# Four transformer-like stages on one core: FP4 rounding constants from one AND+OR pass, one joint exp/ln table at the top, a new order of the work, and four matrix products that nobody reads

## The chip, the cores and the metric

The kernel runs on one core of a Trainium2 chip. A core has five engines that run side by side and wait for each other through semaphores: TensorE (PE, matrix products, with its weight loads shown apart as PEld), VectorE (DVE), ScalarE (ACT), GpSimd (POOL) and SyncE (SP), whose queue issues the DMAs. The time is device microseconds (us) of one launch, the median of several runs; less is better. The profile is of one execution, and its span runs from its first to its last instruction. TensorE's clock has two levels, 1.2 and 2.4 GHz; the profile gives the granted clock as a share of the full one, so 0.50 is the lower level.

## The reference, cut to what matters

x has 8 samples of 512 tokens with 128 features, all in float32. Four stages follow, each as `x = x + layernorm(stage(layernorm(x)))`:

```python
# 1: four blocks of linear attention with a GELU feed-forward of width 512
Q = elu(x @ Wq + bq) + 1;  K = elu(x @ Wk + bk) + 1;  v = x @ Wv + bv
V = Q * sum_s(K * v) / (Q * sum_s(K) + 1e-6)
x = ln(gelu(gelu(V @ Wo + bo)) + x);  x = ln(gelu(gelu(x @ W1 + b1) @ W2 + b2) + x)
# 2: layernorm, int-quantised fc1 with SiLU, fc2, halved and added to the input
# 3: gated linear recurrence over the tokens: a = exp(8 r logsigmoid(lambd)), h = a * h_before + b
# 4: FP4 feed-forward, width 352: gate and up products, silu(gate) * up, down product
def fp4_quant_dequant(x):                       # in blocks of 16 along the last axis
    scale = max(max(abs(xb)) / 6, 1e-12);  xn = xb / scale
    return GRID[searchsorted(MID, abs(xn))] * sign(xn) * scale     # GRID 0 .5 1 1.5 2 3 4 6
```

In the FP4 stage the input (512 x 128 for each sample), the hidden values (512 x 352 for each sample) and the three weight matrices are each rounded to that grid and multiplied back by their scales. In the range of a power of two the grid's step is fixed: 0.5 below 2, 1 from 2 to 4, 2 from 4 to 6. Adding a large constant to a float and subtracting it again rounds to such a step; the constant depends on the exponent of xn alone.

## The kernel before

Everything lies in the on-chip memory; only the 8 samples, the weights and the 8 results cross the DMA queues. A tile holds one sample as 128 partitions by 512 columns, in two forms: tokens on the partitions (`res`) or features on the partitions (`xT`), and TensorE turns one into the other by products with a unit matrix (`turn`, L927). Each engine has one instruction list, written out by hand as a sequence of calls with a sample number: `gelu_a(3)` is the first GELU of step 3. The order within an engine is what that list says; between engines there are only semaphore waits.

The first part of the program is the attention stage: 32 steps (8 samples by 4 blocks), laid out as a software pipeline in which `slot(t)` issues two steps at a time. The start is written out without `slot`. There each engine waits for one sample's chain: products `q`, `k`, `v` (L945, L950, L955), ACT's `relu_q`, `exp_q`, `relu_k`, `exp_k`, `log_z` (Ln, L569) and `exp_z` (Exp, L574), which make the divisor, DVE's `z_side` (L1382), product `wo_` (L962), ACT's two GELUs (L581, L586), POOL's `sum1` (L316), the turn `in1`, DVE's statistics `stats1` (L1388) and `norm1` (L1397), and the turn `out1`. ACT holds one table of functions at a time. `exp_table` (L619) and `gelu_table` (L623) ask for a table by name; where none is asked for, a load is put in ahead of the function that needs it. The first `exp_table` stands behind `gelu_b(1)`.

The second part takes the 8 samples through the stages 2 to 4, in a staggered order in which several samples are under way at once. Its order, and the PSUM bank of every product (tables `B_A` to `B_V`), are written out as well. It overlaps the last attention steps: `stats2b(31)` (L1405) and `norm2b(31)` on DVE close the attention, and what stands around them in the lists belongs to samples 0 to 2 of the second part. For some passes the list picks the engine: `lift`, `rescale`, `center`, `copy` and squares for a mean of squares exist on two or three engines.

The FP4 stage of sample n: `peak_x`, `divide_x` (the largest of each block, its inverse, xn), `exponent` (L1594: the exponent bits, by one AND), `magic_x` (L1615: max with 1, times 1.5 * 2^22: the rounding constant), `round_x_` (L1619, add it), `lift_x` (subtract it; DVE L1625 or POOL L481), `rescale_x` (times the scale; DVE L1634 or POOL L490), a turn, a copy, the products `gate_up`, SiLU on ACT, `gated` (L1648), and the same for the hidden values on tiles of 128 x 1408: `peak_h` (L1655), `scales_h`, `invert_h` (L1662), `divide_h` (L1589), `exponent_h` (L1594), `magic_h` (ACT L844 for samples 1 to 6, DVE L1680 for 0 and 7), `round_h` (L1685), `lift_h` (DVE L1692 for 0, 3, 4, 7; POOL L498 for 1, 2, 5, 6), `rescale_h` (DVE L1699 for 2, 5, 6, 7; POOL L505 for 0, 1, 3, 4), three turns, copies, the product `down_o` (L1169), a mean of squares, POOL's inverse root `inv_o`, and `add_o` (L1270) into the result. `quant_weight` makes the same passes over the weights, in 10 steps each for two groups, between the attention steps. `restore_res` (L451) is a POOL pass over 128 x 512 that the result of a sample also waits for.

Of the kernel before, what the change touches and what calls it, by code (L numbers as in the profile page):

```python
# [28 lines left out]
MAGIC1, MAGIC0 = 0.71875 * 2 ** 22, 1.25 * 2 ** 22  # L29
# [22 lines left out]
B_T = ((0, 7, 5), (1, 3, 2), (6, 7, 5), (0, 7, 6), (1, 2, 6), (3, 1, 3), (6, 1, 6), (1, 4, 1))
B_O = (1, 4, 3, 5, 4, 3, 6, 1)
B_W = (4, 1, 7)
B_V = 4


def sandwich(nc, x, wa, wo, w1, w2, vb, wri, vecs, q1, q2, s1, s2, wgu, wd, out):
    with ExitStack() as ctx:
# [209 lines left out]
        def _(pool):  # L269
# [238 lines left out]
            sum2(17); sum1(21); inv1(20); inv1(21); inv2(17); center_res(0); round1(20); sum2(18); round1(21)  # L508
            center_res(1); weight(0); center_res(4); inv2(18); sum1(22); sum2(19); sum1(23); inv1(22); inv1(23)
            inv2(19); round1(22); sum2(20); round1(23); weight(1); center_res(3); weight(2); weight(3); weight(4)  # L510
            center_res(2); inv2(20); sum1(24); sum1(25); inv1(24); sum2(21); inv1(25); inv2(21); round1(24)
            round1(25); center_res(6); sum2(22); inv2(22); sum1(26); sum1(27); sum2(23); inv1(26); inv1(27)
# [1313 lines left out]
```

## Time and profile before

| | us |
|---|---|
| median of 3 runs (lowest, highest) | 648.63 (647.33, 649.62) |
| the profiled execution's own time | 650.39 |
| its span | 648.6 |
| PE busy in the span | 577.9 (89%) |
| DVE busy | 538.7 (83%) |
| ACT busy | 532.1 (82%) |
| POOL busy | 411.4 (63%) |

A busy share over the whole span mixes stages with different limits. It is to be read by stretches: a stretch in which one engine's busy time is nearly its length is bound by that engine. A row of the timeline is start, duration, engine, line, operation, out<-in, and, in brackets, how long the engine stood idle before it and who ended the wait. A row of the chain of waits is start, length, and what ended last there. A group row has count, busy us and mean ns of one.

### The profile page before, as it was taken

The page shows a single profiled execution, that of the slowest core. Times are in us where ns is not written, and L with a number is a line of the kernel's source. Part 1 is how long each engine was busy: PE and PEld are TensorE (multiplying, and loading weights), DVE is VectorE, ACT ScalarE, POOL GpSimd, SP SyncE. Part 2 cuts the span into 40 slices and gives each one's busy share as a digit, 9 for nine tenths or more (in the row PEclk, how much of TensorE's full clock was granted, in tenths as well). Part 3 has the DMA queues.
Part 4 walks back from the last instruction along what each step waited for, and adds up shares of the span by engine and source line. Part 5 has one row for each costly group of instructions (what it writes and reads, how often), then busy time and mean ns, then how long its engine had stood idle before and what let it go on. Part 6 is the DMA issues. An engine that isn't in the chain of part 4 may idle for free.

```text
span 648.6 us, 8583 instructions
## 1 busy us (share of the span) xinstructions
PE 577.9 (89%) x2315; PEld 352.1 (54%) x2315; DVE 538.7 (83%) x1650; ACT 532.1 (82%) x1060; POOL 411.4 (63%) x468
## 2 busy tenths in 40 slices
PE   4679999999999999899999999999986897668764
PEld 2336656655655665555565666565544455356553
DVE  7595878778678778988878888789999999999993
ACT  3979898899889889989999976879888869966521
POOL 6344554643754654868655577787769796685582
PEclk9789999999999999999999999999997999879976
DMA  9200000000000010000000000000000000000002
GB/s 267 64 1 2 1 6 15 1 29 1 0 22 0 2 30 0 1 6 0 2 0 2 0 2 2 0 2 0 2 1 2 0 1 1 0 18 18 16 18 65
DMA packets 13103, 9.63 MB, mean 15 GB/s; under 512 B 960, under 2 KB 11648, under 8 KB 13056
## 3 DMA queue, kind: packets, MB, share of 16 engines
q1 hardware_dynamic: 13056, 9.09, 4.8%
q8 instruction: 19, 0.31, 0.2%
q14 instruction: 28, 0.23, 0.1%
HBM read 6.99 MB, written 2.10 MB: 14 GB/s over the span
## 4 chain that ended last, share of the span: by engine, by line
PE 44%; DVE 28%; ACT 15%; issue 6%; POOL 5%; DMA 1%; POOLq 0%; SPq 0%; DVEq 0%; ACTq 0%
PE bank L990 11%; PE bank L927 6%; PE bank L945 4%; PE bank L962 4%; DVE res L1270 3%; PE bank L955 3%; PE bank L979 3%; PE bank L981 3%; PE bank L980 3%; ACT L619 3%; PE bank L1086 2%; ACT rT L590 2%; PE bank L950 2%; DVE amax L1655 2%; DVE qx L1589 2%
## 5 line engine op out<-in xcount | busy, mean ns | idle before, releaser
L979 PE MATMUL bank<-x1h,w1h 128*128 128x512 f32 x128 | 84.8, 662 | 2.8 <-DVE x1l L1421 1.7
L333 POOL TENSOR_SCALAR ve<-mv 128x4 f32<-128x4 f32 x32 | 16.3, 508 | 96.8 <-DVE mv L1408 96.5
L990 PE MATMUL bank<-rT,iT 128*128 128x512 f32 x128 | 65.4, 592 | 0.0
L990 PE MATMUL bank<-hS,iT 128*128 128x512 f32 x128 | 65.4, 592 | 0.0
L1388 DVE BATCH_NORM_STATS2 st<-bank 128x6 f32<-128x128 f32 x128 | 28.4, 284 | 33.3 <-PE bank L927 33.3
L590 ACT ACTIVATE hS<-bank,vb_sb 128x512 f32<-128x512 f32 x64 | 43.9, 688 | 14.6 <-PE bank L981 14.4
L1149 PE MATMUL bank<-wguT,xT 128*128 128x352 f32 x128 | 44.8, 486 | 11.5 <-DVE rT L1648 9.4
L981 PE MATMUL bank<-x1h,w1l 128*128 128x512 f32 x128 | 50.4, 394 | 0.0
L980 PE MATMUL bank<-x1l,w1h 128*128 128x512 f32 x128 | 50.4, 394 | 0.0
L590 ACT ACTIVATE rT<-bank,vb_sb 128x512 f32<-128x512 f32 x64 | 44.1, 689 | 3.7 <-PE bank L981 3.6
L1149 PEld LDWEIGHTS bank<-wguT,xT 128*128 128x128 f32 x128 | 24.1, 201 | 27.9 <-issue 14.1
L979 PEld LDWEIGHTS bank<-x1h,w1h 128*128 128x128 f32 x128 | 24.2, 189 | 27.2 <-issue 13.7
L962 PE MATMUL bank<-vT,iT 128*128 128x512 f32 x64 | 34.9, 627 | 4.0 <-DVE vT L1382 3.9
L334 POOL TENSOR_TENSOR rs<-ve,nhalf 128x4 f32<-128x4 f32 x32 | 35.9, 1122 | 2.7
L927 PEld LDWEIGHTS bank<-ident,rT 128*128 128x128 f32 x192 | 24.1, 143 | 22.6 <-issue 20.8
L1086 PE MATMUL bank<-hT,w1f 128*128 128x512 f32 x64 | 34.0, 613 | 2.1 <-ACT sg L836 1.6
L945 PE MATMUL bank<-xT,iT 128*128 128x512 f32 x64 | 34.6, 624 | 1.1 <-ACT xT L543 0.8
L328 POOL TENSOR_TENSOR rs<-ve,nhalf 128x4 f32<-128x4 f32 x32 | 33.8, 1055 | 2.7
L950 PE MATMUL bank<-xT,iT 128*128 128x512 f32 x64 | 34.7, 627 | 0.8 <-ACT x1T L600 0.3
L955 PE MATMUL bank<-xT,iT 128*128 128x512 f32 x64 | 32.9, 596 | 1.4 <-DVE att L1359 1.4
L980 PEld LDWEIGHTS bank<-x1l,w1h 128*128 128x128 f32 x128 | 24.4, 190 | 17.6 <-issue 17.5
L1414 DVE TENSOR_SCALAR n<-bank,mv,rs 128x128 f32<-128x128 f32 x64 | 21.9, 403 | 14.1 <-POOL rs L334 14.0
(272 smaller groups left out, 1870.9 us busy)
## 6 DMA issues: line engine op xcount, KB each, us to landing
res<-in_x SPq DMA_DIRECT2D x8, 256.0 KB, 5.2
iT<-in_w SPq DMA_DIRECT2D x8, 256.0 KB, 2.8
out_x<-res SPq DMA_DIRECT2D x8, 256.0 KB, 2.3
iT<-in_wa SPq DMA_DIRECT2D x4, 193.5 KB, 3.1
q_sb<-in_q SPq DMA_DIRECT2D x2, 256.0 KB, 4.4
s_sb<-in_s SPq DMA_DIRECT2D x2, 256.0 KB, 5.3
iT<-in_wo SPq DMA_DIRECT2D x4, 64.0 KB, 2.0
wgu_sb<-in_wgu SPq DMA_DIRECT2D x2, 128.0 KB, 4.6
```

The lines of the kernel that those rows point to most:

```text
L590: act.activation(hq4[c][:], bank[c % 2][:], ACT.Gelu_apprx_tanh, bias=vec(n, V_B1 + c))\
L927: last = pe.transpose(dst[:, c * P:(c + 1) * P], src[:, c * P:(c + 1) * P], ident[:])
L945: pe.matmul(bank[4 + n % 2 * 2][:], was[n // NB % 2][:, 0:P], row(xT, n % NB), start=True, stop=True)\
L950: pe.matmul(bank[5 + n % 2 * 2][:], was[n // NB % 2][:, P:2 * P], row(xT, n % NB), start=True, stop=True)\
L955: pe.matmul(bank[4 + n % 2 * 2][:], was[n // NB % 2][:, 2 * P:3 * P], row(xT, n % NB), start=True, stop=True)\
L962: pe.matmul(bank[5 + n % 2 * 2][:], wos, row(vT, n % NB), start=True, stop=True).then_inc(s["wo_done"], 1)
L979: pe.matmul(bank[c % 2][:], hi, x1h[n % 2][:], start=True, stop=False)
L980: pe.matmul(bank[c % 2][:], hi, x1l[n % 2][:], start=False, stop=False)
L981: pe.matmul(bank[c % 2][:], lo, x1h[n % 2][:], start=False, stop=True).then_inc(s["h_done"], 1)
L990: mm = pe.matmul(bank[2][:], w2s[n // NB % 2][:, c * P:(c + 1) * P], hq4[c][:], start=(c == 0), stop=(c == K - 1))
L1086: pe.matmul(bank[B_F[n][k]][:], w1f[:, k * P:(k + 1) * P], hT[n % 2][:], start=True, stop=True)\
L1149: last = pe.matmul(bank[(B_G, B_U)[g][n][c]][:, 0:INNER], row(xT, n)[:, c * P:(c + 1) * P], wguT[:, g, :], start=True, stop=True)
```

## The change

Five things change.

**The constant by one pass.** `exponent` and the multiplication behind it go. One DVE pass over the bits takes an AND with 0x40800000 and an OR with 0x0B400000. For xn from 2 to 4 that gives 1.5 * 2^23, from 4 to 8 it gives 1.5 * 2^24, and below 2 a tiny number. The larger of this and 1.5 * 2^22 is taken where the constant is used: `round` and `lift` become scalar_tensor_tensor passes (max, then add; max, then subtract). They run on DVE for all samples; ACT's `magic_h` and POOL's `lift_x` and `lift_h` are gone, and with them the constant tile `magic0`. `quant_weight` has 9 steps a group.

**The table.** `exp_table(0)` (a table that holds Exp and Ln) stands first on ACT.

**Products that nobody reads.** `keep_warm` issues one product of the unit matrix with a sample behind `k(1)`, and three behind `in1(1)`, into bank 0.

**The order.** The lists of all four engines from about step 20 on, and the bank tables, are others. Engines change with it: on POOL `rescale_h` runs for samples 0 to 6 and `rescale_x` for 1 to 7, so DVE keeps one of each; `copy_q` comes to DVE twice, `copy_z` twice more, `copy_e` and `scale_h` twice less; `stats_a` is on DVE for 7 samples, not 2.

```diff
-MAGIC1, MAGIC0 = 0.71875 * 2 ** 22, 1.25 * 2 ** 22
+CLASS, MAGIC, LEAST = 0x40800000, 0x0B400000, 1.5 * 2 ** 22
...
-B_A = (6, 4, 6, 7, 5, 1, 0, 7)
+B_A = (4, 4, 6, 7, 0, 1, 0, 3)
...
-            copy_in(0); relu_q(0); exp_q(0); copy_in(1); relu_k(0); exp_k(0); relu_q(1); copy_in(2); exp_q(1)
+            exp_table(0); copy_in(0); relu_q(0); exp_q(0); copy_in(1); relu_k(0); exp_k(0); relu_q(1); copy_in(2)
...
+            def keep_warm(times):
+
+                for _ in range(times):
+                    pe.matmul(bank[0][:], ident[:], row(xT, 0), start=True, stop=True)
...
-            turn_in(0); q(0); turn_in(1); k(0); turn_in(2); q(1); turn_in(3); k(1); v(0); v(1); q(2); wo_(0); wo_(1)
+            turn_in(0); q(0); turn_in(1); k(0); turn_in(2); q(1); turn_in(3); k(1); keep_warm(1); v(0); v(1); q(2)
+            wo_(0); wo_(1); turn_in(4); turn_in(5); in1(0); q(3); in1(1); keep_warm(3); out1(0); out1(1); k(2); k(3)
...
+            def lift(dst, m, x):
+
+                return dve.scalar_tensor_tensor(out=dst, in0=m, scalar=LEAST, in1=x, op0=ALU.max, op1=ALU.add)
+
+            def lower(dst, m, x):
+
+                return dve.scalar_tensor_tensor(out=dst, in0=m, scalar=LEAST, in1=x, op0=ALU.max, op1=ALU.subtract,
+                                                reverse1=True)
...
-            def exponent(m, x):
-
-                return dve.tensor_scalar(m.bitcast(I32), x.bitcast(I32), 0x7F800000, None, ALU.bitwise_and)
+            def magic(m, x):
+
+                return dve.tensor_scalar(m.bitcast(I32), x.bitcast(I32), CLASS, MAGIC, ALU.bitwise_and, ALU.bitwise_or)
...
-                step(exponent(qmx[p], qxx[p][:]))
-                step(dve.tensor_scalar(qmx[p], qmx[p], 1.0, 1.5 * 2 ** 22, ALU.max, ALU.mult))
+                step(magic(qmx[p], qxx[p][:]))
...
-                dve.tensor_tensor(qx[p][:], qx[p][:], qm[p], ALU.add).then_inc(s["qh_done"], 1)
+                lift(qx[p][:], qm[p], qx[p][:]).then_inc(s["qh_done"], 1)
```

The order at three places. Line numbers of the changed kernel are its own.

ACT at the start, from the Exp of k of step 1 (`exp_k(1)`) to the first GELU (`gelu_a(0)`, into a1), before:

```order
L563 ACTIVATE att<-att 128x512
L569 ACT_TABLE_LOAD
L569 ACTIVATE att<-att,eps_col,ksum 128x512
L574 ACT_TABLE_LOAD
L574 ACTIVATE att<-att 128x512
L569 ACT_TABLE_LOAD
L569 ACTIVATE att<-att,eps_col,ksum 128x512
L574 ACT_TABLE_LOAD
L574 ACTIVATE att<-att 128x512
L623 ACT_TABLE_LOAD
L581 ACTIVATE a1<-bank5,vb_sb 128x512
```

and now:

```order
L547 ACTIVATE att<-att 128x512
L553 ACTIVATE att<-att,eps_col,ksum 128x512
L558 ACTIVATE att<-att 128x512
L553 ACTIVATE att<-att,eps_col,ksum 128x512
L558 ACTIVATE att<-att 128x512
L607 ACT_TABLE_LOAD
L565 ACTIVATE a1<-bank5,vb_sb 128x512
```

The four loads ahead of the two Ln and the two Exp are gone; the load by name ahead of the GELU stays. One load stands at the head of either list.

PE at the start, from the turn ahead of `k(1)` to `v(0)` and around `in1(1)`, before:

```order
L927 MATMUL bank3<-ident,hT1 128x128 x4
L950 MATMUL bank7<-xT,iT 128x512
L955 MATMUL bank4<-xT,iT 128x512
...
L945 MATMUL bank6<-xT,iT 128x512
L927 MATMUL bank7<-ident,cp1 128x128 x4
L927 MATMUL bank5<-ident,n1 128x128 x4
```

and now:

```order
L903 MATMUL bank3<-ident,hT1 128x128 x4
L926 MATMUL bank7<-xT,iT 128x512
L984 MATMUL bank0<-xT,ident 128x512
L931 MATMUL bank4<-xT,iT 128x512
...
L921 MATMUL bank6<-xT,iT 128x512
L903 MATMUL bank7<-ident,cp1 128x128 x4
L984 MATMUL bank0<-xT,ident 128x512 x3
L903 MATMUL bank5<-ident,n1 128x128 x4
```

One product into bank 0 stands ahead of `v(0)` (bank 4), and three stand between the turn `in1(1)` (bank 7 from cp1) and the turn `out1(0)` (bank 5 from n1).

DVE at the end, from `peak_h(7)` (TENSOR_REDUCE) to the first `add_o` behind the sample's last pass, before:

```order
L1655 TENSOR_REDUCE amax<-rT 128x88
L1580 TENSOR_SCALAR scl1<-amax 128x88
L1699 TENSOR_TENSOR rT<-qx0,scl0 128x1408
L1662 RECIPROCAL sinv<-scl1 128x88
L1589 SCALAR_TENSOR_TENSOR qx1<-rT,sinv 128x1408
L1594 TENSOR_SCALAR vT<-qx1 128x1408
L1680 TENSOR_SCALAR vT<-vT 128x1408
L1685 TENSOR_TENSOR qx1<-qx1,vT 128x1408
L1692 TENSOR_TENSOR qx1<-qx1,vT 128x1408
L1699 TENSOR_TENSOR rT<-qx1,scl1 128x1408
L1270 SCALAR_TENSOR_TENSOR res<-bank4,rs_o,res 128x128 x4
```

and now:

```order
L1642 TENSOR_REDUCE amax<-rT 128x88
L1559 TENSOR_SCALAR scl1<-amax 128x88
L1649 RECIPROCAL sinv<-scl1 128x88
L1577 SCALAR_TENSOR_TENSOR qx1<-rT,sinv 128x1408
L1582 TENSOR_SCALAR vT<-qx1 128x1408
L1568 SCALAR_TENSOR_TENSOR qx1<-vT,qx1 128x1408
L1572 SCALAR_TENSOR_TENSOR qx1<-vT,qx1 128x1408
L1679 TENSOR_TENSOR rT<-qx1,scl1 128x1408
L1251 SCALAR_TENSOR_TENSOR res<-bank0,rs_o,res 128x128 x4
```

`rescale_h(6)` (rT from qx0) has left the stretch for POOL, one of the two passes that made the constant is gone, and six `add_o`, not four, stand behind `rescale_h(7)` (one of them is shown).

## Rows read from the trace of the kernel before

**Rows 1.** Stretches: length, busy PE PEld DVE ACT POOL, clock, DMA share, GB/s.

```profile
46.00:255.00 209.00, 208.05 (x788) 123.06 (x787) 159.66 (x574) 192.22 (x290) 109.08 (x126) 1.00 0.03 8
255.00:440.00 185.00, 181.86 (x732) 108.90 (x731) 154.23 (x572) 161.98 (x295) 131.97 (x163) 1.00 0.00 1
440.00:632.00 192.00, 152.59 (x684) 99.06 (x682) 185.29 (x348) 143.92 (x424) 143.54 (x131) 0.94 0.02 6
632.00:648.60 16.60, 7.34 (x36) 6.47 (x36) 5.83 (x17) 2.93 (x11) 3.86 (x5) 0.67 0.22 63
```

**Rows 2.** Timeline of the start: ACT's Ln of step 0, DVE's `z_side(1)`.

```profile
18.51 1.28 ACT L569 ACT_TABLE_LOAD   x1
19.81 0.81 ACT L569 ACTIVATE att<-att,eps_col,ksum 128x512 f32<-128x512 f32 x1
...
26.66 0.75 DVE L1382 SCALAR_TENSOR_TENSOR vT<-att,kv 128x512 f32<-128x512 f32 x1 [2.65 <-ACT att L574]
```

**Rows 3.** The chain of waits in the start, in order of time.

```profile
27.47 2.07 PE bank L962 x2
29.54 2.56 PE bank L927 x12
32.10 1.69 PE bank L945 x2
```

**Rows 4.** A stretch of 2 us in the start, columns as in rows 1.

```profile
24.00:26.00 2.00, 1.54 (x2) 0.00 (x0) 0.02 (x2) 1.97 (x2) 0.00 (x0) 0.50 0.00 0
```

**Rows 5.** Timeline of the start on PE: the turn `out1(0)`.

```profile
37.21 1.11 PE L927 MATMUL bank<-ident,n 128*128 128x128 f32 x4 [2.98 <-DVE n L1397]
```

**Rows 6.** Timeline of PE around `in2(31)`, the turn of the first row.

```profile
425.23 0.60 PE L927 MATMUL bank<-ident,rT 128*128 128x128 f32 x4
425.67 1.02 PE L1086 MATMUL bank<-hT,w1f 128*128 128x512 f32 x2
426.53 3.60 PE L1095 MATMUL bank<-att,w2f 128*128 128x512 f32 x8
429.96 1.02 PE L1086 MATMUL bank<-hT,w1f 128*128 128x512 f32 x2
```

**Rows 7.** Groups of DVE by line and form: count, busy us, mean ns.

```profile
L1685 DVE TENSOR_TENSOR qx<-qx,qm 128x1408 f32<-128x1408 f32 x4 | 6.5, 1619 | 0.1
L1594 DVE TENSOR_SCALAR qm<-qx 128x1408 int32<-128x1408 int32 x4 | 3.5, 878 | 0.0
L1615 DVE TENSOR_SCALAR q_sb<-q_sb 128x512 f32<-128x512 f32 x8 | 3.4, 427 | 0.3
L1619 DVE TENSOR_TENSOR a<-a,q_sb 128x512 f32<-128x512 f32 x4 | 2.7, 685 | 0.1
L1535 DVE COPY xT<-bank 128x512 f32<-128x512 f32 x3 | 2.0, 669 | 0.0
...
L1270 DVE SCALAR_TENSOR_TENSOR res<-bank,rs_o,res 128x128 f32<-128x128 f32 x32 | 8.8, 340 | 8.8 <-POOL rs_o L394 8.8
```

**Rows 8.** Groups of ACT and POOL by line and form.

```profile
L844 ACT ACTIVATE qm<-qm,magic 128x1408 f32<-128x1408 f32 x3 | 4.4, 1471 | 1.3 <-DVE qm L1594 1.3
...
L498 POOL TENSOR_TENSOR qx<-qx,qm 128x1408 f32<-128x1408 f32 x2 | 6.3, 3170 | 6.1 <-DVE qx L1685 6.1
L505 POOL TENSOR_TENSOR rT<-qx,scl 128x1408 f32<-128x1408 f32 x4 | 10.7, 2672 | 0.0
```

**Rows 9.** Timeline of DVE: a pass of two tensors and a number, `gate_x(3)`.

```profile
482.67 0.69 DVE L1539 SCALAR_TENSOR_TENSOR vT<-vT,xT 128x512 f32<-128x512 f32 x1
```

**Rows 10.** Timeline of DVE and POOL at the end of sample 7.

```profile
626.29 0.89 DVE L1680 TENSOR_SCALAR vT<-vT 128x1408 f32<-128x1408 f32 x1
...
628.02 4.10 POOL L451 TENSOR_TENSOR res<-res,nmu 128x512 f32<-128x512 f32 x2
...
628.88 2.34 DVE L1692 TENSOR_TENSOR qx<-qx,vT 128x1408 f32<-128x1408 f32 x1
...
631.26 2.35 DVE L1699 TENSOR_TENSOR rT<-qx,scl 128x1408 f32<-128x1408 f32 x1
```

More of the change, by code:

```diff
@@ L506, in rescale_h @@
                     .then_inc(s["hq_done"], 1)
[L508 to L512, printed above, removed]
@@ L1784, in _ @@
-            lift_h(7, hs_done=7); rescale_h(7); add_o(4, res_whole=3); add_o(5, res_whole=6); add_o(6, res_whole=7)
-            add_o(7, res_whole=8)
+            v_side(25); stats2b(20); z_side(25); rest1(23); norm2b(20); quant_weight(9); stats1(24); stats1(25)
+            quant_weight(10); norm1(24); stats2b(21); quant_weight(11); norm1(25); norm2b(21); q_round(26); rest1(24)
+            q_side(26); q_round(27); k_side(26); q_side(27); k_side(27); v_side(26); z_side(26); v_side(27)
+            z_side(27); stats2b(22); quant_weight(12); rest1(25); norm2b(22); quant_weight(13); stats1(26)
@@ new lines, in _ @@
+            scale_h(2, hT_ready=2); stats_d(0); stats_a(5); add_d(0); add_a(5, res_centered=7); copy_z(1, zT_ready=1)
+            center_w(); stats_a(6); stats2b(31); add_z(1); stats_d(1); gate_x(0); norm2b(31); add_d(1)
+            stats_2(1, sq2_done=1); copy_z(2); drive(0); scan(0); add_z(2); add_a(6, res_centered=6); stats_d(2)
+            stats_s(0); add_d(2); add_s(0); stats_3(0); copy_z(3); scale_h(5, hT_ready=5); stats_a(7); gate_x(1)
+            add_z(3); copy_e(2, xT_ready=2); peak_x(0); divide_x(0); magic_x(0); round_x_(0); lift_x(0); rescale_x(0)
@@ new lines, in _ @@
+            drive(6); scan(6); divide_h(2); divide_x(4); add_s(5); magic_x(4); add_o(0, res_whole=1); magic_h(2)
+            round_x_(4); gated(3, 0); round_h(2); lift_x(4); add_s(6); peak_x(5); lift_h(2); divide_x(5); gate_x(7)
+            magic_x(5); gated(3, 1); drive(7); round_x_(5); scan(7); lift_x(5); gated(3, 2); gated(3, 3); peak_x(6)
+            peak_h(3); divide_x(6); scales_h(3); add_s(7); invert_h(3); gated(4, 0); magic_x(6); gated(4, 1)
+            divide_h(3); gated(4, 2); magic_h(3); gated(4, 3); round_h(3); round_x_(6); lift_h(3)
@@ new lines, in _ @@
+            add_o(1, res_whole=2); peak_h(4); peak_x(7); scales_h(4); lift_x(6); divide_x(7); invert_h(4)
+            gated(5, 0); divide_h(4); magic_x(7); magic_h(4); round_x_(7); round_h(4); gated(5, 1); lift_h(4)
+            gated(5, 2); gated(5, 3); peak_h(5); scales_h(5); invert_h(5); divide_h(5); lift_x(7); magic_h(5)
+            gated(6, 0); gated(6, 1); round_h(5); lift_h(5); gated(6, 2); gated(6, 3); peak_h(6); scales_h(6)
+            invert_h(6); divide_h(6); gated(7, 0); magic_h(6); round_h(6); gated(7, 1); lift_h(6); gated(7, 2)
@@ L1788 @@
+            gated(7, 3); peak_h(7); scales_h(7); invert_h(7); divide_h(7); magic_h(7); round_h(7); lift_h(7)
+            rescale_h(7, hq_done=7); add_o(2, res_whole=3); add_o(3, res_whole=4); add_o(4, res_whole=5)
+            add_o(5, res_whole=6); add_o(6, res_whole=7); add_o(7, res_whole=8)
 def kernel(**inputs):
```

462 lines of the change are left out of this document (210 added, 252 removed).

## Prediction

> **What bounds the kernel now.** I read the busy time by stretches first. From 46 to 255 us PE is busy for 208.05 of 209.00 us, from 255 to 440 for 181.86 of 185; from 440 to 632 DVE is busy for 185.29 of 192, and in the last 16.6 us nobody is busy for even half of it [rows 1]. So there are four regimes: a start up to 46 us in which one sample's chain of waits decides, a part bound by PE, a part bound by DVE, and a drain. A microsecond saved counts only where it is saved on the bound of its regime. The chain of waits says what ends last in the start: ACT (table loads, Ln, Exp), then DVE's `z_side`, then PE's products [rows 2, 3]. In the start PE runs at the lower clock: the stretch from 24 to 26 us was granted 0.50 [rows 4], two products of `wo_` took 2.07 us there [rows 3] where two of the same size take 1.02 later [rows 6], and the turn `out1(0)` took 1.11 us [rows 5] against 0.60 [rows 6].
>
> **The sum, part by part.** It is made against the profiled execution, 650.39 us (a span of 648.6 and 1.79 around it). That one lies 1.76 above the median of 648.63, and I take this off at the end.
>
> *The table, −5.1.* The load ahead of the first Ln takes 1.28 us, and the Ln itself 0.81 behind it [rows 2]. The lists show that two Ln and two Exp in a row each have such a load, and that all four go; the load at the head only takes the place of one that stood ahead of the first Exp, when ACT waits for the first sample anyway. What waits for the last of these Exp is `z_side(1)`, idle for 2.65 us until ACT's L574 was done [rows 2], and behind it `wo_(1)` is on the chain [rows 3]. So 4 × 1.28 = 5.1 us come off the chain, and nothing else stands ready to be late instead: PE and DVE both idle there. Is the saving passed on? At 46 us the program becomes PE-bound with the same list up to about step 19, so PE begins its full stretch earlier and stays earlier; I count all of it. The least it could be is 2.65, if something else took over as soon as `z_side`'s own wait is used up.
>
> By the Trainium skill, "ScalarE: Activation LUTs", section "What ACT_TABLE_LOAD costs", a switch also drains for about 1.38 us, 2.66 in all, so four would give back 10.6 and an estimate from that page would put the time 5.5 us lower. The trace speaks against a hidden drain behind the load: the load starts at 18.51, and the Ln starts at 19.81, 1.30 later [rows 2].
>
> *The four unread products, −1.7.* They read a sample that is already there and write bank 0, so they wait for nothing new. Three at the full clock take 3 × 0.86 = 2.6 us (products of this size start 0.86 apart: 425.67 to 426.53 [rows 6]), and the place where they stand was idle for 2.98 us [rows 5]. One ahead of `v(0)` is hidden, as `v(0)`'s reader on DVE stands behind the work on `k(1)`. What they may bring is PE at its full clock in the chain: 2.07 + 2.56 + 1.69 = 6.32 us of the chain are PE at 0.50 [rows 3], and with `out1(0)` some 7.4 [rows 5]; half of that, 3.7, is the most there is to gain. The least is a loss: three products at 0.50 take 5.2 us, 2.2 more than the idle time. With four loads gone PE also idles less between the products than it did. But in PE's place ACT's GELUs and POOL's sums would partly end last, so I take about half of the gain, 1.7.
>
> *The part bound by PE, 0.* The same products run; that DVE, ACT or POOL do them in another order costs nothing while PE is busy for 99% of it [rows 1]. If that cover went, each microsecond that PE idles would count in full.
>
> *The last part, −2.2.* It is bound by DVE, and begins when the attention ends: with `in2(31)`, `stats2b(31)` and `norm2b(31)`. Ahead of `in2(31)` PE now has more work of the second part: two `fc1` (1.72), one `fc2` (from 426.53 to 429.96, 3.43) and four small turns (two of 0.44 as from 425.23 to 425.67, two of about 0.33): +6.7 [rows 6]. Of DVE's own work, 3.4 us less stand between `stats2b(31)` and `norm2b(31)`, since those instructions now lie elsewhere in the list; so `norm2b(31)` comes 3.3 later, measured from the end of the start. From there to `rescale_h(7)` I count DVE's instructions in the two lists:
> - one pass of 0.427 less for each of 8 inputs, −3.4 [rows 7], and DVE's own two `magic_h` less, 2 × 0.89, −1.8 [rows 10];
> - three `rescale_h` and two `rescale_x` go to POOL: 3 × 1.62 + 2 × 0.69, −6.3 [rows 7];
> - four `lift_h` and four `lift_x` come from POOL: 4 × 1.62 + 4 × 0.69, +9.2 [rows 7];
> - three copies more, 3 × 0.67, +2.0 [rows 7]; about three and a half passes like `gate_x` (0.69 each [rows 9]) are done earlier, −2.4; two `add_o`, each four instructions of 0.34 [rows 7], stand behind `rescale_h(7)` now, −2.7.
>
> That is −5.4, and with +3.3 gives about −2.2. The two `add_o` cost nothing behind: DVE waits 15 us for the last product there [rows 1].
>
> No row shows a pass with AND and OR together, nor `round` as a scalar_tensor_tensor on 1408 columns. The nearest: an AND alone takes 0.878 [rows 7], a pass with two float operations 0.89 [rows 10], a pass of two tensors and a number on 512 columns 0.69 [rows 9] against 0.685 for two tensors alone [rows 7]. By these the new forms cost what the old did, 0 more; that is the value I take. If the second operation did make a pass slower, the nearest row of a slow pass is 2.35 in place of 1.62 [rows 7, 10], 1.45 times as long; on 16 passes of 1.62 and 16 of 0.69 that is +16, and the last rival bounds it higher still. A gain is excluded below a few tenths, since the forms do not move less data.
>
> The Trainium skill has a rule against this change: "Vector Engine (DVE) Microarchitecture Reference", section "Points that are easy to get wrong", says that a scalar_tensor_tensor on two sources in SBUF that are not bf16 runs at half throughput. The last rival below is that case; the 0.69 against 0.685 contradicts it.
>
> *Two engines side by side, −2.3.* While POOL works on a large pass, DVE's passes are longer: 2.34 and 2.35 us beside POOL's 4.10 [rows 10] where the group mean is 1.62 [rows 7]. POOL loses four `lift_h` of 3.17 and four `lift_x` (by columns about 1.15), and gains three `rescale_h` of 2.67 and two `rescale_x` (about 0.97): −12.7 − 4.6 + 8.0 + 1.9 = −7.3 us [rows 8]. DVE beside POOL gets 1.62/2.35 = 0.69 of its work done, so 7.3 us less of it return 2.3. From 0 to 5 is possible, as the passes meet elsewhere. ACT loses 6 × 1.47 = 8.8 [rows 8], which is off the bound: 143.92 of 192 [rows 1].
>
> *The drain, 0.* It keeps its chain of turn, copy, `down_o`, square, root, `add_o`, at a clock of 0.67 [rows 1].
>
> Sum: −5.1 − 1.7 − 2.2 − 2.3 = −11.3; 650.39 − 11.3 = 639.1, less 1.76 is **637.3 us**. I take the likeliest case from 631 to 642.
>
> **The rivals.**
> - *The last part gives nothing back.* PE's 6.7 us ahead of the attention's end count, while DVE's list is no shorter in time because its new order waits (192 − 185.3 = 6.7 us of idle now [rows 1]; as much again would be enough). For it: the order is wholly new. Against: DVE's list is so dense that a wait in it has much to stand behind. Then only start and delay remain: −5.1 − 1.7 + 3.3 = −3.5, or 645.1.
> - *The clock does not rise.* PE stays at 0.50 in the start in spite of the products, and the three delay `out1(0)`. For it: a granted 0.50 with PE busy for 1.54 of 2 us [rows 4], so being busy alone did not raise it. Against: the chain with fewer loads has shorter pauses. Then +1.7 + 2.2: 641.2.
> - *More is gained*, by the full 3.7 of the clock, 5 of the meetings with POOL and 3 of DVE's idle time: −16 or so, about 632 and below.
> - *Slower: POOL's `rescale_h` becomes the wait.* Seven samples now pass through it, and each is 2.67 [rows 8] in which the sample's three turns, `down_o` and `add_o` wait; if DVE has nothing of another sample to do, the whole pass is idle time. All seven give 18.7, and −11.3 + 18.7 = +7.4 or 656.0; it decides from 11.3/2.67, from five of the seven on. Against: four of them run there now, and POOL is busy for 143.5 of 192 [rows 1].
> - *Slower: the new form runs at half rate.* By columns a pass of two tensors costs (1.619 − 0.685)/896 = 1.04 ns a column [rows 7]; doubled, that is +1.47 on 16 passes and +0.53 on 16: +32, so about 669.
>
> **How the numbers follow.** Forecast 0.68, the last part gives nothing back 0.14, the clock stays low 0.08, more is gained 0.04, POOL as the wait 0.04, half rate 0.02. The range for 8 in 10 runs from 630 to 645. What a measurement of this kernel can tell from no change is 0.3%, 1.95 us. The first four cases lie below 646.7 but for the upper tail of the second, of which I give 0.03 to no change and 0.02 to slower; with the last two that leaves 0.89 faster, 0.03 the same, 0.08 slower.
>
> **What would show it.** `z_side(1)` starts about 5 us earlier, with no load between ACT's Ln and Exp; if it starts less than 4 earlier, the first step is wrong. PE's chain products there take 1.0 and not 2.07, and `out1(0)` 0.6 and not 1.11; otherwise the second is. PE is still busy for 99% in a stretch of some 200 us that begins about 7 earlier. The group of `round` on 1408 columns stays near 1.62 and the AND and OR pass near 0.88. DVE stays busy for 96% from the attention's end to `rescale_h(7)`; if it idles for 10 us or more there, behind POOL or PE, the last part was misjudged. The prediction is wrong if the time is above 645, above all if the start shows its gain and the end has lost it.

## The result, and the profile after

| | before | after |
|---|---|---|
| median (lowest, highest), us | 648.45 (647.33, 649.62) | 632.67 (631.67, 633.33) |
| ratio, 95% interval | | 0.9755 [0.9733, 0.9778] |
| profiled execution's own time, span | 650.39, 648.6 | 633.33, 631.5 |
| DVE, POOL busy in the span | 538.7, 411.4 | 527.0, 385.7 |

The change makes the kernel 15.8 us faster, 2.4%; the forecast was 11.3. The time lies in the stated range, but in part by luck: the start gave 3.7 us less than the sum had for it, and the passes beside POOL gave some 8 us more, as the trace shows. Busy time by stretches of the kernel after, to be held against [rows 1] (length, busy PE, PEld, DVE, ACT, POOL, granted clock, DMA share, GB/s):

```profile
43.00:252.00 209.00, 208.15 (x787) 123.12 (x787) 159.38 (x573) 192.03 (x289) 109.63 (x125) 1.00 0.03 8
252.00:437.00 185.00, 181.66 (x730) 108.86 (x729) 151.92 (x582) 160.80 (x285) 132.02 (x164) 1.00 0.00 1
437.00:615.00 178.00, 149.78 (x688) 96.69 (x686) 171.95 (x337) 136.62 (x417) 110.22 (x116) 0.93 0.01 4
615.00:631.50 16.50, 7.38 (x36) 6.54 (x36) 8.11 (x26) 3.84 (x19) 11.10 (x13) 0.69 0.34 96
```

The regimes are the same; the one bound by DVE, cut here at round numbers, is 14 us shorter (16.9 from event to event, below). To see where time is gained and lost on the way, one takes events that both kernels have. POOL's second root of the start (norm1(1), the 2nd of its line), the 21st of that line, and the last root of the attention (norm2b(31)), before:

```profile
36.05 1.04 POOL L328 TENSOR_TENSOR rs<-ve,nhalf 128x4 f32<-128x4 f32 x1
...
261.75 1.04 POOL L328 TENSOR_TENSOR rs<-ve,nhalf 128x4 f32<-128x4 f32 x1
...
431.69 1.04 POOL L334 TENSOR_TENSOR rs<-ve,nhalf 128x4 f32<-128x4 f32 x1
```

and after:

```profile
32.99 1.04 POOL L328 TENSOR_TENSOR rs<-ve,nhalf 128x4 f32<-128x4 f32 x1
...
259.01 1.04 POOL L328 TENSOR_TENSOR rs<-ve,nhalf 128x4 f32<-128x4 f32 x1
...
431.93 1.04 POOL L334 TENSOR_TENSOR rs<-ve,nhalf 128x4 f32<-128x4 f32 x1
```

So the start gives 3.06 us, the PE-bound part keeps 2.74 of it, and at the end of the attention the changed kernel is 0.24 us *behind*: it has done more of the second part by then. (b_both below, with nearly the same start and the old order, has this last root at 428.81 us.) All the rest, 17 us, is gained between there and `rescale_h(7)`, which ended at 633.61 [rows 10] and now ends at 616.67. The drain behind it lasts 15.0 us before and 14.8 after.

**The start after.** Timeline of DVE, POOL and PE:

```profile
22.16 0.75 DVE L1361 SCALAR_TENSOR_TENSOR vT<-att,kv 128x512 f32<-128x512 f32 x1
22.83 4.22 DVE L1243 TENSOR_SCALAR hT<-res,mv,rstd 128x128 f32<-128x128 f32 x8
...
24.39 1.29 POOL L316 TENSOR_TENSOR r<-a,xT 128x512 f32<-128x512 f32 x1 [5.00 <-ACT a L570]
...
27.10 0.87 PE L903 MATMUL bank<-ident,hT 128*128 128x128 f32 x4 [2.45 <-DVE hT L1243]
27.77 1.06 PE L903 MATMUL bank<-ident,r 128*128 128x128 f32 x4
28.62 1.92 PE L921 MATMUL bank<-xT,iT 128*128 128x512 f32 x2
```

and of before:

```profile
27.33 2.13 DVE L1262 TENSOR_SCALAR hT<-res,mv,rstd 128x128 f32<-128x128 f32 x8
...
29.37 1.27 POOL L316 TENSOR_TENSOR r<-a,xT 128x512 f32<-128x512 f32 x1 [10.24 <-ACT a L586]
```

`z_side(1)` (L1361) starts at 22.16, 4.5 us earlier than in [rows 2], and has lost its wait. But the eight instructions of `norm_in(4)` and `norm_in(5)` behind it now take 4.22 us where they took 2.13: ACT's GELUs come earlier too, so POOL's `sum1` now runs beside them. The turn of sample 5 waits for them, and `in1(0)` (27.77) stands behind that turn on PE. PE's clock has fallen by then, to 0.50 from 28 to 30 us, so that `q(3)` (28.62) takes 1.92 us where two products of its size take 1.02 [rows 6]. That is the stall that took the place of the table loads.

**The last part after.** The stretch from norm2b(31)'s root to `rescale_h(7)`, columns as above, before and then after:

```profile
433.00:633.60 200.60, 159.59 (x711) 102.92 (x709) 193.67 (x380) 150.69 (x442) 150.89 (x142) 0.94 0.02 6
```

```profile
433.00:616.70 183.70, 153.78 (x697) 98.54 (x696) 177.46 (x354) 140.53 (x422) 115.46 (x122) 0.93 0.01 4
```

It is 16.9 us shorter: DVE's busy time falls by 16.2, its idle time from 6.9 to 6.2. Groups of DVE there, before:

```profile
L1589 DVE SCALAR_TENSOR_TENSOR qx<-rT,sinv 128x1408 f32<-128x1408 f32 x8 | 15.4, 1928 | 0.2
L1270 DVE SCALAR_TENSOR_TENSOR res<-s_sb,rs_d,res 128x128 f32<-128x128 f32 x28 | 10.3, 426 | 0.9 <-POOL rs_d L394 0.8
L1553 DVE TENSOR_TENSOR_SCAN cp<-iT 128x512 f32<-128x512 f32 x4 | 6.3, 1577 | 0.1
```

and after:

```profile
L1577 DVE SCALAR_TENSOR_TENSOR qx<-rT,sinv 128x1408 f32<-128x1408 f32 x8 | 12.9, 1617 | 0.1
L1251 DVE SCALAR_TENSOR_TENSOR res<-s_sb,rs_d,res 128x128 f32<-128x128 f32 x28 | 7.9, 345 | 0.5 <-POOL rs_d L393 0.5
L1568 DVE SCALAR_TENSOR_TENSOR qx<-vT,qx 128x1408 f32<-128x1408 f32 x4 | 6.5, 1617 | 0.0
L1532 DVE TENSOR_TENSOR_SCAN cp<-iT 128x512 f32<-128x512 f32 x4 | 4.9, 1217 | 0.1
L1582 DVE TENSOR_SCALAR vT<-qx 128x1408 int32<-128x1408 int32 x4 | 3.5, 886 | 0.0
```

Passes that the change does not touch got shorter: `divide_h` from 1.928 to 1.617 (8 of them, 2.5 us), `add_d` from 0.426 to 0.345 (28, 2.3), a scan from 1.577 to 1.217 (4, 1.4). If each DVE pass is set against the shortest of its line and form, the passes there are longer by 22.1 us in all before and by 11.5 after. So of the 16.2 us about 10.6 are passes that are not held up any more, and what is left, 5.6, is less work. Other groupings of the forms give 9 to 12 for the first and so 4 to 7 for the second. The new forms cost what the old did: `round_h` as a scalar_tensor_tensor 1.617, the AND and OR pass 0.886.

### The profile page after: what moved, and what is told of

Read it like the earlier page. It is cut to its first block, busy times and chain, and to the rows that moved or that the text cites. A ratio compares the mean times of both kernels' runs of the same rounds, so it can differ in the third digit from the quotient of the medians.

```text
span 631.5 us, 8573 instructions
## 1 busy us (share of the span) xinstructions
PE 575.1 (91%) x2323; PEld 349.5 (55%) x2323; DVE 527.0 (83%) x1657; ACT 519.0 (82%) x1046; POOL 385.7 (61%) x461
## 4 chain that ended last, share of the span: by engine, by line
PE 59%; DVE 23%; POOL 6%; ACT 6%; issue 4%; DMA 1%; POOLq 0%; SPq 0%; DVEq 0%; ACTq 0%
PE bank L966 14%; PE bank L903 8%; PE bank L955 4%; PE bank L921 4%; PE bank L957 4%; PE bank L956 4%; PE bank L938 4%; PE bank L1067 3%; PE bank L931 3%; PE bank L926 3%; PE bank L1076 3%; PE bank L1046 2%; DVE res L1251 2%; DVE qx L1568 2%; DVE rT L1635 1%
## 5 line engine op out<-in xcount | busy, mean ns | idle before, releaser
L333 POOL TENSOR_SCALAR ve<-mv 128x4 f32<-128x4 f32 x32 | 19.5, 610 | 100.7 <-DVE mv L1387 100.3
L1130 PE MATMUL bank<-wguT,xT 128*128 128x352 f32 x128 | 49.7, 525 | 11.7 <-ACT xT L811 7.4
L1130 PEld LDWEIGHTS bank<-wguT,xT 128*128 128x128 f32 x128 | 26.0, 219 | 27.5 <-ACT xT L811 8.9
L328 POOL TENSOR_TENSOR rs<-ve,nhalf 128x4 f32<-128x4 f32 x32 | 34.2, 1069 | 2.7
L1393 DVE TENSOR_SCALAR n<-bank,mv,rs 128x128 f32<-128x128 f32 x64 | 21.9, 403 | 16.2 <-POOL rs L334 16.1
L334 POOL TENSOR_TENSOR rs<-ve,nhalf 128x4 f32<-128x4 f32 x32 | 33.5, 1046 | 2.7
L956 PEld LDWEIGHTS bank<-x1l,w1h 128*128 128x128 f32 x128 | 24.4, 191 | 17.2 <-issue 16.9
L938 PE MATMUL bank<-vT,iT 128*128 128x512 f32 x64 | 32.9, 595 | 0.4 <-DVE vT L1361 0.3
```

The lines of the kernel that those rows point to most:

```text
L328: pool.tensor_tensor(rs1[:, n % 2, :], ve1[:, n % 2, :], nhalf[:], ALU.pow).then_inc(s["rs1_ready"], 1)
L938: pe.matmul(bank[5 + n % 2 * 2][:], wos, row(vT, n % NB), start=True, stop=True).then_inc(s["wo_done"], 1)
L956: pe.matmul(bank[c % 2][:], hi, x1l[n % 2][:], start=False, stop=False)
L1130: last = pe.matmul(bank[(B_G, B_U)[g][n][c]][:, 0:INNER], row(xT, n)[:, c * P:(c + 1) * P], wguT[:, g, :], start=True, stop=True)
```

## The experiments

Theory A came from these rows: a DVE pass and a POOL pass can shut each other out for a whole pass, the new order keeps them apart at the end, and the start runs into it. Its rivals are written into each expectation.

**b_table: the table alone, in the kernel before.**

```diff
-            copy_in(0); relu_q(0); exp_q(0); copy_in(1);
+            exp_table(0); copy_in(0); relu_q(0); exp_q(0); copy_in(1);
```

> The kernel before with the joint exp/ln table named at the head of ACT's list and nothing else. Theory A (the four loads are gone, but the time they give back meets a new wait): z_side(1) starts 4.8 us earlier than the 26.66 of before, then DVE's norm_in(4) and norm_in(5) take about 4.2 us in place of 2.13, since they now lie beside POOL's sum1 passes, and the turn in1(0) is only about 3 us earlier; the whole is 2 to 3 us faster, 645.5 to 646.5. Theory B (the prediction's first step as written): everything behind z_side(1) is 5.1 earlier and stays so, 643.4.

Measured: 646.50 against 649.34 before, 0.9951 [0.9932, 0.9970], 2.8 us. Timeline of DVE:

```profile
21.77 0.75 DVE L1382 SCALAR_TENSOR_TENSOR vT<-att,kv 128x512 f32<-128x512 f32 x1
22.44 4.33 DVE L1262 TENSOR_SCALAR hT<-res,mv,rstd 128x128 f32<-128x128 f32 x8
```

`z_side(1)` is 4.9 us earlier, the layer norms take 4.33. Theory A holds; the full 5.1 is excluded by the interval (it would be a ratio of 0.992).

**b_both: the table and the unread products, in the kernel before.** The edit is that of b_table and the lines on `keep_warm` of the change's diff.

> The kernel before with the table at the head and the four unread products, its order otherwise unchanged. Theory A: the start of the changed kernel in full, out1(0) near 34.15 as there, the steady part 3.1 us earlier than before, and nothing from the end: 645.4. Then about 12.7 of the change's 15.8 us lie in the order and the rounding of the last part. Theory B: 6.8 us faster, 641.7, and the last part gives about 9.

Measured: 646.82 against 649.34, 0.9957 [0.9937, 0.9977]: the products add nothing to b_table that can be told. Theory B's 641.7 is out; theory A's 645.4 lies inside the interval, near its end. Some 13 of the change's 15.8 us lie behind the start.

**a_cold: the changed kernel without the unread products.**

```diff
-k(1); keep_warm(1); v(0)
+k(1); v(0)
-in1(1); keep_warm(3); out1(0)
+in1(1); out1(0)
```

> The changed kernel without the four unread products. Theory A: the products bring TensorE's clock up for out1(0), out1(1) and k(3) alone, 0.5 to 1 us together; without them out1(0) takes 1.1 us and not 0.65 and the time is 633.2 to 633.7. Theory B (prediction): 1.7 us, 634.4. If they bring nothing, 632.7.

Measured: 632.36, 0.9735 [0.9713, 0.9757] of before: no slower than with them. Stretch of the start without the products, then with them (columns as above):

```profile
34.00:36.00 2.00, 1.68 (x8) 1.28 (x9) 1.86 (x7) 1.06 (x2) 1.57 (x4) 0.51 0.00 0
36.00:38.00 2.00, 2.00 (x5) 0.95 (x4) 2.00 (x6) 1.13 (x3) 0.40 (x1) 0.64 0.00 0
```

```profile
34.00:36.00 2.00, 1.17 (x9) 0.94 (x10) 1.86 (x7) 1.16 (x2) 1.75 (x5) 1.00 0.00 0
36.00:38.00 2.00, 1.99 (x7) 0.64 (x6) 2.00 (x6) 1.82 (x4) 0.38 (x1) 1.00 0.00 0
```

Behind the three products the clock does rise, from 0.51 to 1.00, and nothing of it shows in the time: DVE is busy for 1.86 and 2.00 of 2.00 us in either kernel. Theory B is out. Of theory A's 0.5 to 1 us the two intervals leave room for the lower end; the last sentence of the expectation fits best.

The chain that the prediction wanted to speed up lies elsewhere. Its `wo_(1)`, 2.07 us in [rows 3], takes 1.12 without any unread product:

```profile
22.66 1.12 PE L938 MATMUL bank<-vT,iT 128*128 128x512 f32 x2 [0.33 <-DVE vT L1361]
```

So there the clock is up once the table loads are gone: granted 1.00 from 22 to 26 us, where the kernel before has 0.85 and then 0.50. And the turns and `q(3)` behind it run ahead of the three products, at the lower clock with them and without (`q(3)` 1.92 and 1.91 us). The products reach `out1(0)`, 0.65 us in place of 1.01, and what stands behind it.

**a_order: the moved layer norm.** In the changed kernel:

```diff
-turn_in(4); turn_in(5); in1(0); q(3); in1(1); keep_warm(3); out1(0); out1(1); k(2)
+turn_in(4); in1(0); q(3); in1(1); keep_warm(3); out1(0); out1(1); turn_in(5); k(2)
-norm_in(4); norm_in(5); stats_in(6); stats1(0); stats1(1); q_round(2)
+norm_in(4); stats_in(6); stats1(0); stats1(1); q_round(2)
-norm1(0); norm1(1); norm_in(6)
+norm1(0); norm1(1); norm_in(5); norm_in(6)
-scale1(0); copy_in(5); scale1(1)
+scale1(0); scale1(1); copy_in(5)
```

> The changed kernel with norm_in(5) moved on DVE from ahead of stats1(0) to behind norm1(1), stats_in(6) ahead of stats1(0), turn_in(5) moved on PE behind out1(1), and copy_in(5) behind scale1(1) on ACT. Theory A: with no layer norm of DVE beside POOL's sum1, in1(0) starts near 25.7 and not 27.77, norm1(0) and out1(0) come 1 to 2 us earlier, and the steady part keeps it: 631 to 631.7. Rival (the start is set by the roots on POOL and by DVE's own work, whatever norm_in(5) does): out1(0) moves by less than 0.5 and the time stays at 632.7.

Measured: 630.31, 0.9706 [0.9692, 0.9720]. Timeline of DVE and PE:

```profile
22.58 1.11 DVE L1243 TENSOR_SCALAR hT<-res,mv,rstd 128x128 f32<-128x128 f32 x4
...
25.53 0.65 PE L903 MATMUL bank<-ident,r 128*128 128x128 f32 x4 [1.14 <-POOL r L316]
26.02 1.02 PE L921 MATMUL bank<-xT,iT 128*128 128x512 f32 x2
...
30.64 0.66 PE L903 MATMUL bank<-ident,n 128*128 128x128 f32 x4 [0.57 <-DVE n L1376]
```

`norm_in(4)` takes 1.11 again, `in1(0)` starts at 25.53 and not 27.77, `out1(0)` at 30.64 and not 34.15. That is 3.5 us, more than the 1 to 2 expected: 2.2 are there at `in1(0)`, and 1.2 come between `in1(0)` and `in1(1)`, where PE now runs at 1.00 (`q(3)` takes 1.02 us and not 1.92). This is the missing part of the table's gain.

**a_twopass: the constant by two passes again, in the new order.**

```diff
-return dve.tensor_scalar(m.bitcast(I32), x.bitcast(I32), CLASS, MAGIC, ALU.bitwise_and, ALU.bitwise_or)
+step(dve.tensor_scalar(m.bitcast(I32), x.bitcast(I32), 0x7F800000, None, ALU.bitwise_and))
+return dve.tensor_scalar(m, m, 1.0, 1.5 * 2 ** 22, ALU.max, ALU.mult)
```

> The changed kernel with its constant made by two passes again (an AND of the exponent bits, then max with 1 and a multiplication), everything else as changed. Theory A (the last part is bound by DVE, whose list is dense): 8 passes of 0.43 and 8 of 0.89 more on DVE, +10.5 us, 643. Rival (the last part is set by chains through POOL, ACT and PE that hide a pass on DVE): +0 to +4, 633 to 637.

Measured: 644.41, 0.9928 [0.9901, 0.9955]; 11.7 us above the changed kernel. The last part:

```profile
433.00:627.00 194.00, 156.20 (x696) 100.75 (x694) 186.84 (x368) 141.07 (x422) 117.09 (x122) 0.92 0.01 4
```

It is 10.3 us longer for 9.4 more of DVE: work on DVE counts in full there, and the rival is out.

**b_quant: the rounding alone, in the old order.** The new rounding functions stand in the kernel before; in its lists POOL's eight lifts go and DVE's come in, as

```diff
-round_x_(1); peak_h(0);
+round_x_(1); lift_x(1); peak_h(0);
-copy_q(2); magic_h(1, hm_done=1); silu_g(2, 0);
+copy_q(2); silu_g(2, 0);
```

> The kernel before in its own order, with the new rounding alone: one AND and OR pass, round and lift as scalar_tensor_tensor, all lifts on DVE right behind their rounds, no magic_h on ACT and no lift on POOL. Theory A (the gain of the last part is the order, which lays DVE's two-input passes and POOL's away from each other, and less work on DVE; the rounding alone puts more on DVE than it takes): DVE gets -3.4 - 1.8 + 9.2 = +4.0, so 650 to 653. Rival (the rounding itself is the gain, by the waits for ACT and POOL that go): 640 to 645.

Measured: 650.24 against 649.01, 1.0013 [0.9993, 1.0033]: no difference that can be told, at the lower edge of theory A's range; its rival is out. POOL is busy for 22 us less in the last part (150.89 to 128.89), and DVE, at 195.14, for 1.5 more. The rounding gains nothing by itself in the old order. In the new one a second pass for the constant costs its full time (a_twopass); the whole old rounding in the new order was not run, so what the order alone is worth stays open.

**b_thin and a_thin: POOL's passes made short.** In either kernel:

```diff
-pool.tensor_tensor(tok(dst), tok(row(res, n)), over(gain[:, n, :]), ALU.mult)
+pool.tensor_tensor(thin(dst), thin(row(res, n)), thin(over(gain[:, n, :]), True), ALU.mult)
```

and the same for `restore_res`; `thin` takes 4 of each 128 columns.

> The kernel before with POOL's passes over 128x512 that centre a sample and that restore it (L456 and L451 there) cut to 16 of 512 columns, so that part of the layer norms is left out; every instruction and wait stays. Theory A (DVE waits out the POOL passes that it meets, and that time is lost on the path): DVE's passes beside them were longer by 9.4 (L456) and 5.8 us (L451) in the last part, so about 15 us less in all, 634 (from 649), of which a part may be POOL's shorter chain. Rival (the meetings cost DVE time that its waits would have taken anyway): 0 to 4 us, 645 to 649.

> The changed kernel with the same POOL passes cut to 16 of 512 columns, so that part of the layer norms is left out. Theory A (the new order already keeps DVE's two-input passes away from them): DVE's passes beside them were longer by only 2.3 us in its last part, so 2 to 3.5 us less, 629.2 to 630.7. Rival (what these passes cost lies in POOL's own chain and not in meetings with DVE): as much less as in the kernel before.

Measured: b_thin 635.43 against 650.41, 0.9788 [0.9758, 0.9818], 15.0 us less. a_thin 631.34, 0.9721 [0.9697, 0.9744], where the changed kernel had 0.9755: 1.3 us by the medians, 2.2 by the ratios, with overlapping intervals, so at or below the low end of the 2 to 3.5 expected. The same POOL passes, made short, are worth 15 us in the old order and 1 to 2 in the new one. The last part of b_thin:

```profile
431.00:619.00 188.00, 156.66 (x712) 100.67 (x710) 180.21 (x382) 149.65 (x442) 128.76 (x141) 0.95 0.02 7
```

DVE has the same list as before, and 13.5 us less busy time. From norm2b(31)'s root to `rescale_h(7)` this run is 12.7 us shorter, so most of the 15.0 lies there. Its drain is 2.6 us shorter as well: `down_o(7)` takes 2.9 us in it and not the 4.7 of before, and that part says nothing about meetings.

**a_restore: four POOL passes put back beside DVE.** In the changed kernel (the four leave the drain):

```diff
-rescale_h(4); rescale_x(7); rescale_h(5); inv_o(2, SUM)
+rescale_h(4); restore_res(2); restore_res(3); rescale_x(7); rescale_h(5); restore_res(4); restore_res(5); inv_o(2, SUM)
```

> The changed kernel with four restore_res of POOL (1.04 us each) moved from the drain to between rescale_h(4), rescale_h(5) and inv_o(2), so beside DVE's passes; DVE's own work and order are the same. Theory A (a two-input pass of DVE that meets a POOL pass waits for all of it): rescale_h(7) ends 2 to 4 us later, 634.7 to 636.7. Rival (DVE is only slowed to 0.69 of its rate, and the list lets it do other things): +0.3 to +1.3. If the two engines don't disturb each other: 632.7.

Measured: 634.19, 0.9758 [0.9719, 0.9796]. By the trace the last part is 0.9 us longer, so theory A's 2 to 4 was too much, and the number alone lies in the rival's range. Which of the two acts is read from the passes. POOL and DVE there:

```profile
599.28 3.43 POOL L450 TENSOR_TENSOR res<-res,nmu 128x512 f32<-128x512 f32 x2
...
600.19 1.63 DVE L1577 SCALAR_TENSOR_TENSOR qx<-rT,sinv 128x1408 f32<-128x1408 f32 x1
```

Two passes of 1.04 take 3.43, and DVE's keeps its 1.63: here POOL came second, and POOL waited. Only one DVE pass was held up, by 0.84 (1.53 us at 590.26, where the same pass takes 0.69 in the changed kernel). A meeting costs the one that comes second.

**micro: the meeting by itself.** A program of its own: ten kinds of DVE pass, three times alone, then four times beside three of POOL's.

> Not the network: the output is left zero. DVE runs ten kinds of pass, each three times alone and then four times while POOL runs three products of 128x1408 (the form of rescale_h). Kinds in order: sum of two tensors 1408 wide, scalar_tensor_tensor 1408, two float operations on one tensor 1408, AND on int32 1408, AND and OR on int32 1408, reduction 1408 to 88, product of PSUM and SBUF 352, copy of PSUM 512, statistics of 128, layer norm of 128. Theory A (mutual exclusion): the passes with two inputs in SBUF and those with one input and simple operations meet POOL's pass and come out longer by up to a whole POOL pass of 2.6 us, or POOL's comes out longer; reduction, PSUM and statistics passes are as long as alone. Alone, scalar_tensor_tensor and the sum take 1.62, AND and AND with OR 0.88. Rival (a shared rate): each two-input pass takes 1.4 to 1.5 times as long, and the one-input ones are as alone.

Timeline of DVE (alone x3, beside POOL x4): a sum of two tensors, the AND and OR pass, a reduction, the layer norm; then POOL beside the first and beside the reduction.

```profile
12.74 4.94 DVE L264 TENSOR_TENSOR qx<-qx,qm 128x1408 f32<-128x1408 f32 x3
18.06 13.40 DVE L264 TENSOR_TENSOR qx<-qx,qm 128x1408 f32<-128x1408 f32 x4 [0.26 <-POOL nhalf L240]
...
77.83 2.75 DVE L268 TENSOR_SCALAR qm<-qx 128x1408 int32<-128x1408 int32 x3
80.97 10.57 DVE L268 TENSOR_SCALAR qm<-qx 128x1408 int32<-128x1408 int32 x4 [0.26 <-POOL nhalf L240]
91.57 4.93 DVE L270 TENSOR_REDUCE amax<-rT 128x88 f32<-128x1408 f32 x3
96.88 6.58 DVE L270 TENSOR_REDUCE amax<-rT 128x88 f32<-128x1408 f32 x4 [0.26 <-POOL nhalf L240]
...
134.52 1.11 DVE L274 TENSOR_SCALAR rT<-xT,mv,rstd 128x128 f32<-128x128 f32 x3 [6.67 <-POOL rT L242]
136.01 8.30 DVE L274 TENSOR_SCALAR rT<-xT,mv,rstd 128x128 f32<-128x128 f32 x4 [0.26 <-POOL nhalf L240]
...
18.07 11.92 POOL L242 TENSOR_TENSOR rT<-qx,scl 128x1408 f32<-128x1408 f32 x3
...
96.81 7.91 POOL L242 TENSOR_TENSOR rT<-qx,scl 128x1408 f32<-128x1408 f32 x3
```

Four sums alone would take 6.6 us, three POOL passes 7.9; beside each other DVE ends after 13.40, nearly their sum of 14.5, so they take turns. Four layer norms of 0.37 take 8.30, since three of them wait for a whole POOL pass each. The reduction keeps its 1.64 a pass, and POOL its 7.91. The scalar_tensor_tensor (13.50 for four) and the one-input passes behave like the sum; passes from PSUM and the statistics behave like the reduction. The rival of a shared rate is out.

**a_drain: the clock of the drain.** a_order with unread products of the unit matrix and a weight in the drain:

```diff
-down_o(6, t_ready=21); turn_hq(7, 0, t_ready=20);
+down_o(6, t_ready=21); hold(6); turn_hq(7, 0, t_ready=20);
-turn_hq(7, 2, t_ready=22); down_o(7, t_ready=24)
+hold(1); turn_hq(7, 2, t_ready=22); hold(2); down_o(7, t_ready=24)
```

> The changed kernel with the moved layer norm of the start (as in a_order, 630.3) and with nine unread products of 128x352 on PE in the last 15 us: six behind down_o(6), one ahead of the last turn and two ahead of down_o(7). Theory (the drain is PE's chain at the lower clock: down_o(7) takes 5.2 us where down_o of an earlier sample takes 2.9): the clock stays at 1.00 there, down_o(7) takes 2.9, and the time is about 628. Rival (the clock falls anyway, or other engines end last): 630 to 631; at worst the products delay the turns by 1 us, 631.

Measured: 630.01, 0.9697 [0.9671, 0.9723], against 0.9706 without. One stretch of a_order and of a_drain:

```profile
618.00:620.00 2.00, 2.00 (x11) 2.00 (x10) 1.90 (x8) 0.00 (x0) 1.92 (x4) 0.50 0.92 249
```

```profile
618.00:620.00 2.00, 2.00 (x14) 1.57 (x13) 2.00 (x9) 1.61 (x9) 2.00 (x3) 1.00 0.21 63
```

The clock is 1.00 there and `down_o(7)` takes 2.8 us, not 5.2, but the median gains only 0.3 us, which is within the noise. By the traces the drain behind `rescale_h(7)` is 13.5 us and not 14.8, so about half of the 2.4 is passed on; the theory's 628 was too low. The chain of waits of a_drain says who is late next:

```profile
616.36 5.01 POOL res L450 x5
621.37 0.17 POOL ve_o L392
621.54 0.07 issue
621.61 1.01 POOL rs_o L393
```

Five `restore_res` in a row stand ahead of the last roots on POOL.

**a_last: both mended.** a_drain with `hold(4)` and one `restore_res` behind each of `rescale_h(3)` to `rescale_h(6)` (its last line is not shown):

```diff
-inv_o(1, SUM); rescale_h(3); rescale_x(6); rescale_h(4); rescale_x(7); rescale_h(5); inv_o(2, SUM)
+inv_o(1, SUM); rescale_h(3); restore_res(2); rescale_x(6); rescale_h(4); restore_res(3); rescale_x(7); rescale_h(5); restore_res(4); inv_o(2, SUM)
```

> As a_drain, with four unread products in place of six ahead of the last sample's turns, and with restore_res(2) to restore_res(5) on POOL moved from the drain to right behind rescale_h(3) to rescale_h(6), one each, where DVE's list has products from PSUM, a reduction and a reciprocal. Theory (with the clock up, the drain of a_drain is POOL's row of five restore_res, 5.0 us, and its roots; and one restore_res that meets no two-input pass of DVE costs nothing): rescale_h(7) ends as early as in a_order behind the same start, add_o(7) comes 1.2 to 2 us earlier than in a_drain, 628 to 629. Rival (the moved passes meet DVE's passes after all, as in a_restore, 0.8 each): 630 to 632.

Measured: 628.52, 0.9682 [0.9660, 0.9704]: the fastest here, 21 us below before. Its last `add_o` starts at 622.88:

```profile
622.88 1.13 DVE L1256 SCALAR_TENSOR_TENSOR res<-bank,rs_o,res 128x128 f32<-128x128 f32 x4 [2.27 <-POOL rs_o L393]
```

That is 2.0 us earlier than in a_drain (624.91). Of these 0.7 are there long before the drain (POOL's 21st root of L328 starts at 256.76 us and not 257.48), so what was moved gives about 1.3. The intervals of the two overlap: this last step rests on the traces.

## Why the prediction was right, and where it was not

| step | forecast | measured |
|---|---|---|
| four table loads gone | -5.1 | -4.5 at `z_side(1)` |
| the start as passed on, with the unread products | -6.8 | -3.1 |
| the part bound by PE | 0 | +0.3 |
| PE's added work ahead of norm2b(31), less DVE's | +3.3 | +3.0 |
| less work on DVE from there to `rescale_h(7)` | -5.4 | -5.6 |
| DVE and POOL side by side | -2.3 | -10.6 |
| DVE's idle time there | 0 | -0.7 |
| the drain | 0 | -0.2 |
| sum (profiled executions) | -11.3 | -17.1 |

The forecast column adds up to -11.2 and the prediction's own sum to -11.3, by rounding. The measured column adds up to -16.9; 0.2 is left at the edges of the stretches. They are readings of single traces, and the split between less work and the meetings is good to 1.5 us or so. What the experiments settle are the start (b_table, b_both, a_order), that DVE's work counts in full (a_twopass) and the meetings (b_thin, a_thin, micro). That the time lies in the range is partly luck, as an error of 3.7 us too much and one of 8.3 too little stand against each other.

- *The table.* The size was right to 0.6 us. The step that failed is "nothing else stands ready to be late instead". DVE's layer norms did: with ACT earlier they fell beside POOL's `sum1`, and 2.1 us went there. b_table shows the loss, a_order gets it back. The prediction counted all of the 5.1 as passed on; 3.06 were.
- *The unread products.* 1.7 forecast, nothing measured. The step that failed is which products they would speed up. Of the 6.32 us of PE that the prediction counted at the lower clock, `wo_` came to full clock with the table alone (1.12 us in a_cold), and the turns and `q(3)` lie ahead of the three products and stayed slow. The sign that the prediction named, 1.0 in place of 2.07, came true for that other reason. `out1(0)` did fall to 0.65, but DVE's list hid it.
- *The last part's work.* Both terms, the delay of the attention's end and DVE's shorter list, came out within 0.3 us, the second closer than its reading allows to say. The new forms cost no more than the old, and the half-rate rival is out. The Trainium skill, "Vector Engine (DVE) Microarchitecture Reference", section "Points that are easy to get wrong", says that a scalar_tensor_tensor on two SBUF sources that are not bf16 has half the throughput. The measurement differs: 1.617 against the 1.619 of a plain sum in [rows 7].
- *Side by side with POOL.* This term was mis-sized, and its upper bound of 5 us too. It took two rows of [rows 10] for a rate, 0.69, and multiplied it by the change in POOL's busy time. But these passes are not slower, they wait: micro has whole waits and no shared rate. And `rescale_h`, which grew from four passes to seven, costs little where it lies beside products from PSUM and reductions (about 1.3 us before, 3 after), while the passes that did the harm, `center` and `restore_res`, are nearly as many as before (15 and 13 of the one; of the eight of the other, six now run in the drain); they lie elsewhere. By the traces DVE lost some 10 us beside `center` and 6 beside `restore_res` before, about 15 together, and 3 beside both after; b_thin took 13.5 off DVE's busy time. What counts is which pairs meet and who comes first, not how busy POOL is. By the Trainium skill, "SBUF — State Buffer", section "Who interferes with whom", a DVE pass with two SBUF inputs or in a two-port mode and a GpSimd pass that reads SBUF shut each other out for the whole instruction, and the later one waits. Micro agrees (13.40 for 6.6 and 7.9), and so does a_restore, where POOL was the later one. So the places where POOL's passes stand in the two lists would have had to be compared one by one.

## What to carry to other kernels

Where DVE bounds a stage, look at its groups for passes whose mean lies above the shortest of their form, and at what POOL does beside them: taking such meetings away can give back more than a cheaper formula, and the new formula by itself gave nothing here. When a stall is taken from a chain, everything behind moves, and one should check which two-input passes of DVE then fall beside a POOL pass. A clock that is raised pays only as far as no other engine's list is full, and here the next one in line was once DVE's list and once POOL's; and one should look whether the products that are to raise it stand ahead of the slow ones.

## What the runs showed of the hardware that was not expected

A layer norm of 128 columns with one SBUF input (0.37 us alone) waits for whole POOL passes of 2.6 us, just as a sum of two tensors does, while a reduction that reads 1408 columns is not held up at all. And a PE that idled for 2.45 us ahead of 27.10 was granted 0.85 from 26 to 28 and 0.50 from 28 to 30 us in the changed kernel, while in a_order, with 1.14 us idle at the same place, products ran at full speed throughout (0.65 for the turn). a_cold and b_both, with 2.49 and 2.50 us idle there, fell to 0.50 from 28 to 30 us as well; each of these is one execution.
